# Global attention: places of the service work among the chunks, and its order against scores and exponentials

### What is the reference?

```python
qkv = (X @ W_qkv + b_qkv).reshape(b, l, 16, 3, 64)
Q, K, V = qkv[..., 0, :], qkv[..., 1, :], qkv[..., 2, :]
scores = jnp.einsum('bqhd,bkhd->bhqk', Q, K) / 8 + alibi    # causal: -inf above the diagonal
weights = jax.nn.softmax(scores, axis=-1)
attn = jnp.einsum('bhqk,bkhd->bqhd', weights, V)
x = x + attn.reshape(b, l, 16 * 64) @ W_out + b_out
```

### What was edited?

The steps of the row scores start at chunk 3 and not at chunk 2, and the last of them (`LATE`) is done in chunk 0 of the pair that uses it. The projections lie in chunks 0, 2, 4 and 6, and before in 0 to 3; the other service work moves to other chunks too. TensorE does the service of a chunk ahead of the next chunk's scores, except in chunk 2. ScalarE does the keys ahead of the exponentials of the chunk in chunks 0, 4 and 6. The banks and semaphore values that each piece waits for follow from that; `arow_done` now counts each head, and the functions `summed`, `output`, `inverse_sums` and `added_output` get their bank as an argument.

```diff
-        AT = {2: ROWS[0:1], 3: ROWS[1:3], 4: ROWS[3:5]} | {c: [ROWS[c]] for c in range(5, NCH)}
+        AT = {c: ROWS[c - 3:c - 2] for c in range(3, 7)} | {7: ROWS[4:6], 8: ROWS[6:7], 9: ROWS[7:9], 10: ROWS[9:10], 11: ROWS[10:11]}
+        LATE = ROWS[-1]
...
-                        pe.wait_ge(arow_done, it * 2 + b + 1)
+                        pe.wait_ge(arow_done, it * 4 + 2 * b + j + 1)
...
                     def service(c):
                         g = it + 1
-                        if c == 0:
-                            turn_maxima(it, 1, 0, (avcopy_done, it * 2 + 1))
+                        if c == 0 and not last:
+                            project(g, 1 - q, 0, 0, 1, (arow_done, it * 4 + 2))
+                        if c == 1 and not first:
+                            summed(it - 1, 1, 0, (avcopy_done, it * 2 + 2))
+                        if c == 2:
+                            turn_maxima(it, 1, 1, (arow_done, it * 4 + 2) if last else (alo_done, g * 4 + 1))
                             if not last:
-                                project(g, 1 - q, 0, 0, 1, (avcopy_done, it * 2 + 2))
-                        if c == 1:
-                            if not last:
-                                project(g, 1 - q, 1, 0, 0, (arow_done, it * 2 + 2))
-                            if not first:
-                                summed(it - 1, 1, (avcopy_done, it * 2 + 2) if last else (alo_done, g * 4 + 1))
-                        if c == 2 and not last:
+                                project(g, 1 - q, 1, 0, 0, (alo_done, g * 4 - 1) if first else (arc_done, it * 2))
+                        if c == 3 and not first:
+                            output(it - 1, 0, 1, (arow_done, it * 4 + 4))
+                        if c == 4 and not last:
                             project(g, 1 - q, 0, 1, 0, (alo_done, g * 4 + 2))
-                        if c == 3 and not last:
-                            project(g, 1 - q, 1, 1, 1, (alo_done, g * 4 + 1) if first else (arc_done, it * 2))
-                        if c == 4 and not first:
-                            output(it - 1, 0, (arow_done, it * 2 + 2) if last else (alo_done, g * 4 + 3))
                         if c == 5 and not first:
-                            output(it - 1, 1, (arc_done, it * 2) if last else (alo_done, g * 4 + 4))
-                        if c == 6:
-                            summed(it, 0, (alo_done, g * 4 + 3) if first else (att_done, it * 2 - 1))
-                        if c == 7 and not last:
-                            turn_maxima(g, 0, 1, (alo_done, g * 4 + 4) if first else (att_done, it * 2))
+                            output(it - 1, 1, 1, (att_done, it * 2 - 1))
+                        if c == 6 and not last:
+                            project(g, 1 - q, 1, 1, 0, (alo_done, g * 4 + 3))
+                        if c == 7:
+                            summed(it, 0, 1, (arow_done, it * 4 + 4) if first else (att_done, it * 2))
                         if c == 8 and not last:
-                            values(g, 0, 0, (arc_done, it * 2 + 1))
+                            values(g, 0, 0, (alo_done, g * 4 + 4))
                         if c == 9 and not last:
-                            values(g, 1, 1, (arow_done, g * 2 + 1))
+                            turn_maxima(g, 0, 1, (arc_done, it * 2 + 1))
+                        if c == 10 and not last:
+                            values(g, 1, 0, (avcopy_done, g * 2 + 1))
 
                     for c in range(NCH):
+                        if c != 2:
+                            service(c)
                         for j in range(2):
                             if c + 1 < NCH:
                                 scores(it, q, c + 1, j)
                             elif not last:
                                 scores(it + 1, 1 - q, 0, j)
-                        service(c)
+                        if c == 2:
+                            service(c)
                         steps = [] if last else AT.get(c, [])
                         if len(steps) > 1:
                             row_scores(it + 1, 1 - q, steps[0])
                         weighted(it, q, c)
                         if steps:
                             row_scores(it + 1, 1 - q, steps[-1])
+                        if c == 0 and not first:
+                            row_scores(it, q, LATE)
...
                     for j in range(2):
-                        last = fn(aqm[q][j][D:AUG, half(b)], psum[D:AUG, bank, :], ACT.Copy)
-                    last.then_inc(arow_done, 1)
-
-                def inverse_sums(it, b):
+                        fn(aqm[q][j][D:AUG, half(b)], psum[D:AUG, bank, :], ACT.Copy).then_inc(arow_done, 1)
...
                 def pair(it, q, cols, first=False, last=False):
                     for c in range(NCH):
+                        if c in (0, 4, 6) and not last:
+                            keys(it + 1, 1 - q, c // 2 % 2, c // 4, 1 if c == 0 else 0)
                         for j in range(2):
                             if c + 1 < NCH:
                                 weights(it, q, c + 1, j, cols, first)
                             elif not last:
                                 weights(it + 1, 1 - q, 0, j, cols)
-                        if c == 0:
-                            maxima(it, q, 1, 0)
-                        if not last:
-                            if c < 4:
-                                keys(it + 1, 1 - q, (0, 1, 0, 1)[c], c // 2, (1, 0, 0, 1)[c])
-                            if c == 7:
-                                maxima(it + 1, 1 - q, 0, 1)
                         if c == 1 and not first:
-                            inverse_sums(it - 1, 1)
-                        if c == 6:
-                            inverse_sums(it, 0)
+                            inverse_sums(it - 1, 1, 0)
+                        if c == 2:
+                            maxima(it, q, 1, 1)
+                        if c == 2 and not last:
+                            keys(it + 1, 1 - q, 1, 0, 0)
+                        if c == 7:
+                            inverse_sums(it, 0, 1)
+                        if c == 9 and not last:
+                            maxima(it + 1, 1 - q, 0, 1)
...
                 def pair(it, q, first=False, last=False):
                     for c in range(NCH):
-                        if c < 4 and not last:
-                            parts_of(it + 1, 1 - q, (0, 1, 0, 1)[c], c // 2, (1, 0, 0, 1)[c])
-                        if c == 1 and not first:
+                        if c == 2 and not first:
                             normalised_outputs(it - 1, 1)
-                        if c in (4, 5) and not first:
-                            added_output(it - 1, c - 4)
-                        if c == 6:
+                        if c in (0, 2, 4, 6) and not last:
+                            parts_of(it + 1, 1 - q, c // 2 % 2, c // 4, 1 if c == 0 else 0)
+                        if c == 0 and not first:
+                            row_maximum(it, LATE)
+                        if c in (3, 5) and not first:
+                            added_output(it - 1, c // 4, 1)
+                        if c == 8:
                             normalised_outputs(it, 0)
-                        if c in (8, 9) and not last:
-                            biased_values(it + 1, 1 - q, c - 8, c - 8)
+                        if c in (8, 10) and not last:
+                            biased_values(it + 1, 1 - q, c // 2 - 4, 0)
                         for step in [] if last else AT.get(c, []):
                             row_maximum(it + 1, step)
```

More of the change, by code:

```diff
@@ L633, in weighted, with summed @@
                     last.then_inc(apv_done, 1)
-                def summed(it, b, free):
+                def summed(it, b, bank, free):
                     pe.wait_ge(*free)
@@ L640, in summed, with output @@
                     for j in range(2):
-                        last = mm(psum[rows(j), b, :], ones[:, 0:D], acc[:, b, j, :], start=True, stop=True,
+                        last = mm(psum[rows(j), bank, :], ones[:, 0:D], acc[:, b, j, :], start=True, stop=True,
                                   skip_group_check=True)
                     last.then_inc(asum_done[b], 1)
-                def output(it, b, free, bank=0):
+                def output(it, b, bank, free):
                     pe.wait_ge(*free)
@@ L650, in output @@
                     pe.wait_ge(aon_done[b], it + 1)
-                    mm(psum[:, bank + b, :], awo[:, :], ot[:, half(b)], start=True, stop=True).then_inc(awo_done, 1)
+                    mm(psum[:, bank, :], awo[:, :], ot[:, half(b)], start=True, stop=True).then_inc(awo_done, 1)
                 def pair(it, q, first=False, last=False):
@@ L714, in attn @@
                 pair(it, 1, last=True)
-                summed(it, 1, (att_done, it * 2))
-                output(it, 0, (amax_done, it * NR + NR), 2)
-                output(it, 1, (amax_done, it * NR + NR), 2)
```

(31 more changed lines are left out.)

### What does the profiler show before the change?

How to read it: one execution, slowest core, us unless ns; L and a number is a source line. 1 busy time by engine, 2 the same in 40 slices (tenths; PEclk the granted TensorE clock), 3 DMA queues, 4 the chain that set the end, 5 groups by cost and what they waited for, 6 DMA issues and landing times.

```text
span 3390.9 us, 58685 instructions
## 1 busy us (share of the span) xinstructions
PE 2897.2 (85%) x19136; PEld 1701.2 (50%) x19136; DVE 2047.5 (60%) x4307; ACT 2006.5 (59%) x5037; POOL 1226.8 (36%) x1228
## 2 busy tenths in 40 slices
PE   6887888889888799888988879998898877988888
PEld 4553444466555344445655534444565543444555
DVE  7655555467665555546766555555667655555566
ACT  5664555567666455556766645556676654555666
POOL 3322444433332244443343124445324312444422
PEclk8997999899899799989999989998998998999899
DMA  2000111000000011100000010010001001110000
GB/s 101 1 1 18 34 33 31 1 2 1 30 1 1 19 33 33 31 2 1 1 30 1 1 33 28 24 31 2 1 2 30 1 2 33 32 33 17 2 1 7
DMA packets 41277, 58.28 MB, mean 17 GB/s; under 512 B 9168, under 2 KB 30288, under 8 KB 40784
## 3 DMA queue, kind: packets, MB, share of 16 engines
q1 hardware_dynamic: 41040, 55.21, 5.3%
HBM read 53.09 MB, written 2.10 MB: 16 GB/s over the span
## 4 chain that ended last, share of the span: by engine, by line
PE 57%; ACT 18%; DVE 14%; issue 8%; POOL 1%; SPq 0%; ACTq 0%; DVEq 0%; DMA 0%; POOLq 0%
PE psum L631 5%; ACT psum L814 5%; PE psum L582 4%; PE psum L610 4%; DVE lsq L1207 4%; PE psum L440 4%; ACT akk L887 4%; PE psum L407 3%; PE psum L612 3%; PE psum L481 3%; PE psum L422 3%; PE psum L491 3%; PE psum L380 2%; PE psum L354 2%; PE psum L482 2%
## 5 line engine op out<-in xcount | busy, mean ns | idle before, releaser
L915 ACT ACTIVATE aprobs<-psum,acol 128x512 f32<-128x512 f32 (+3 forms) x768 | 407.8, 577 | 534.2 <-PE psum L612 267.1
L309 POOL TENSOR_TENSOR acc<-acc,aprobs 128x512 f32<-128x512 f32 (+3 forms) x512 | 449.7, 901 | 373.7 <-ACT aprobs L915 373.7
L1207 DVE CUSTOM_DVE_ANT_0 lsq<-psum,arow 128x512 f32<-128x512 f32 (+3 forms) x768 | 396.8, 554 | 292.2 <-PE psum L586 201.5
L269 POOL TENSOR_TENSOR rot<-rot,tsin 128x512 f32<-128x512 f32 x256 | 328.0, 1281 | 640.8 <-DVE tsin L1024 640.8
L814 ACT ACTIVATE psum<-psum,negm 128x128 f32<-128x128 f32 x1024 | 355.8, 361 | 79.9 <-DVE negm L1035 78.6
L278 POOL TENSOR_TENSOR rot<-rot,rn 128x512 f32<-128x512 f32 x256 | 268.0, 1068 | 246.2 <-ACT rn L799 245.7
L631 PE MATMUL psum<-aprobs,v 128*64 128x512 f32 (+3 forms) x1536 | 336.5, 517 | 0.0
L610 PE MATMUL psum<-aqq,akk 128*128 128x512 f32 (+3 forms) x768 | 332.1, 433 | 5.0 <-ACT aqm L895 5.0
L582 PE MATMUL psum<-akk,aqq 64*128 64x512 f32 (+3 forms) x768 | 186.0, 481 | 150.8 <-DVE mz L1207 106.9
L440 PE MATMUL psum<-pt,vw 64*128 64x128 f32 x2048 | 281.9, 283 | 22.0 <-ACT pt L819 22.0
L612 PE MATMUL psum<-aqm,akl 96*128 96x512 f32 (+3 forms) x768 | 280.2, 365 | 0.0
(11 more groups left out here) (132 smaller groups left out, 6316.4 us busy)
## 6 DMA issues: line engine op xcount, KB each, us to landing
arow<-a_rows SPq DMA_DIRECT2D x64, 512.0 KB, 4.8
awq<-a_proj SPq DMA_DIRECT2D x64, 64.5 KB, 1.8
xn<-xt SPq DMA_DIRECT2D x5, 512.0 KB, 3.3
tab<-tables SPq DMA_DIRECT2D x2, 1024.0 KB, 8.8
awv<-a_val SPq DMA_DIRECT2D x32, 64.0 KB, 3.8
abv<-a_bv SPq DMA_DIRECT2D x32, 64.0 KB, 3.8
awo<-a_out SPq DMA_DIRECT2D x32, 64.0 KB, 1.8
out<-x SPq DMA_DIRECT2D x4, 512.0 KB, 2.7
```

The source lines that it names most:

```text
L269: nc.gpsimd.tensor_tensor(r, r, tsin[:, i, :], ALU.add).then_inc((addq_done, addk_done)[i], 1)
L309: nc.gpsimd.tensor_tensor(to, to, new, ALU.add).then_inc(acc_done[j], 1)
L915: fn(aprobs[:, c % 3, j, 0:qn], psum[:, 4 + j, 0:qn], ACT.Exp, bias=acol[:, q, j, kb:kb + 1], scale=D ** -0.5).then_inc(ap_done[j], 1)
L1207: last = nc.vector.tensor_tensor_reduce(junk[:, j, 0:kn], psum[:, 2 + j, 0:kn], arow[:, j, k:k + kn], 1.0, -3e38, ALU.add, ALU.max, accum_ ...
```

### What were the times without the change?

| | |
|---|---|
| time, median of 3 runs | 3400.16 us (3399.16 to 3411.43) |
| profiled execution, its own time | 3392.76 us |
| span of the profile | 3390.9 us |
| mean granted clock of TensorE | 0.931 of full |
| busy, TensorE / its weight loads | 85% / 50% |
| busy, VectorE / ScalarE / GpSimd | 60% / 59% / 36% |

### Did it help?

Change in run time: -4.2%.

| | before | after |
|---|---|---|
| time, median | 3402.55 us (4 runs) | 3260.23 us (4 runs, 3256.01 to 3262.4) |
| ratio, 95% interval | | 0.9576 (0.9554 to 0.9598) |
| span of the profile | 3390.9 us | 3254.2 us |
| TensorE busy, whole span | 2897.2 us | 2838.2 us |
| TensorE not busy (span less busy) | 493.7 us | 416.0 us |

The kernel is 4.2% faster, 142 us. Of the 136.7 us that the span is shorter, 77.7 us are time in which TensorE was not busy and 59.0 us are busy time, although it executes the same number of matmuls.

The account below looks back on a forecast made before the run. TensorE was taken to set the pace in the global attention. Per pair, 4.2 us of waits plus 1.3 of low clock less 1.2 coming back gives 4.3 us, 130 us over about 30 pairs: 3400 - 130 = 3270 us, range 3220 to 3335.

Parts of the forecast that it names:

- TensorE sets the pace, so its waits for VectorE's maxima are what can be won, 4.2 us per pair: Global attention: TensorE busy 232.74 of 260 us; its waits for row maxima and their turning, 25.2 us, should nearly vanish.
- the wait at the turning of the maxima: End of each pair: TensorE waits to turn the second half of the maxima, 5.4 us in the 260 us shown.
- four projections meeting the first row maxima on VectorE: VectorE works at four consecutive key projections while first row scores already queue for it; TensorE waits 19.8 us.
- Two row scores in one chunk give 1.2 us per pair back: Two chunks still hold two row scores each, the second waiting for the first's maximum; estimated loss 1.2 us per pair.
- The waits net 3.0 us per pair, 90 us over 30 pairs: Global attention: 4.2 us of waits won per pair less 1.2 us coming back, over about 30 pairs.
- Low clock costs 1.3 us per pair, some 40 us, and will shrink with the long wait: TensorE's granted clock averages 0.97 over 260 us; the missing 3%, 1.3 us per pair, was counted as won.
- The keys ahead of the exponentials just fit: ScalarE: keys delay exponentials by 2.06 us; first ready 2.7 us after its projection, TensorE has over 2.7 us of other work.

### Why was the prediction right, and where its terms were off?

The kernel became 142 us faster (3402.55 to 3260.23 us), where 130 us (to 3270 us) were forecast. **The main cause is where the service work lies, not its order:** with the projections in chunks 0, 2, 4 and 6, the row scores from chunk 3 on and the last of them in the next pair, VectorE has each row maximum ready nearly in time, TensorE's long wait of 2.13 us per pair goes, and with it the low clock behind it. With the places alone, both orders as before, the kernel took 3240.94 us (ratio 0.9543); with the orders alone it took 3438.06 us (1.0125).

- *TensorE sets the pace, so its waits for VectorE's maxima are what can be won, 4.2 us per pair.* Right. They were 25.2 us between 340 and 600 us, and the wait at the turning of the maxima is gone. The prediction laid the wait on four projections meeting the first row maxima on VectorE. The trace shows that: the maximum that TensorE waited for stood behind a projection on VectorE. But a later start of the row scores alone is no cure: that kernel took 3490.78 us, because the maxima then queue behind an output that VectorE can't normalise until ScalarE delivers (1.81 us), and a wait of 1.87 us stands in the place of the old one.
- *Two row scores in one chunk give 1.2 us per pair back.* The size came out, but not only from where it was put. The three waits that are left are 1.18 us together; the second row scores of the two chunks that hold two wait 0.58 and 0.26 us, and 0.34 us is a row score that waits for the maximum of the chunk before. The prediction took its 1.2 us from no row, so the agreement is partly luck. With the last row score put second into chunk 11 of the pair before, TensorE waited another 1.22 us per pair and the kernel took 3310.15 us.
- *The waits net 3.0 us per pair, 90 us over 30 pairs.* The size per pair is right, the number of pairs is not: only 28 pairs (seven in each of four sequences) prepare a next one, which makes it 84 us. TensorE's idle time in the four attentions fell by 82.1 us.
- *Low clock costs 1.3 us per pair, some 40 us, and will shrink with the long wait.* The mechanism holds, but this term of the sum was too small, by the stretch it was read from: between 340 and 600 us the clock was 0.97, and elsewhere it fell for longer. Over the 10 us behind each of the 28 long waits, what the clock lacks to 1.00 adds up to some 55 us, 1.95 us per wait (an estimate from these windows of the trace of the kernel before). TensorE's busy time in the four attentions fell by 54.8 us, with the same number of matmuls. The mechanism is shown by itself: with two matmuls added in the long wait, nothing moved and no wait removed, the clock between 340 and 600 us stood at 1.00 and the kernel took 3359.23 us, 38 us less than before.
- *The keys ahead of the exponentials just fit.* Right: the first exponential is done at about 469.25 and the scores follow at 469.36 without a wait; in the whole run such waits of the scores are 3.9 us. In the old places the same orders made the scores wait some 0.7 us a pair. But the order was not needed either.

The waits were put some 8 us too high and the clock some 15 us too low. The two errors partly cancel, so the closeness of the sum is in part luck.

That the chip's clock answers to TensorE's activity is also what the Trainium skill says: "the default state is throttled, and activity releases the throttle" (TensorE: Matmul & The Clock Gate, section "What's actually happening"). The trace agrees in the main: a fall to 0.50, that is 1.2 of 2.4 GHz, followed 24 of the 28 long waits before, and 1.00 held between 340 and 600 us where the wait was filled. The section "HAM oscillation — how this bites in real kernels" of that page of the Trainium skill describes a loop that pays for this in every turn; here the filled wait brought 1.35 us per pair on average.

The Trainium skill also calls matmul busy time a bad measure of how close a kernel is to its roofline, because matmuls are pipelined (Perfetto Trace Analysis, opening note). In this case busy time misleads too, but by the clock: the kernel with the later row scores had TensorE busy for 239.41 of 260 us against 232.74 before, and was 2.8% slower, at a mean clock of 0.86 against 0.97.

What stays open: which of the moved places are needed, as the projections were not spread by themselves, with the row scores and the other service work left where they were; whether the orders cost something in the new places (0.9543 without them, 0.9576 with them, the intervals overlap); why four of the 28 long waits were followed by no fall of the clock; and some 0.4 us per pair of the last row score's move.

### What carries over to other kernels?

When the busiest engine waits for a second one, look at what else that second engine has in its queue at that moment, and spread the two kinds of work over the loop; moving one of them only may meet the next busy place, as it did here. Read waits of TensorE together with the granted clock of the microseconds behind them: a wait that pulls the clock down costs more than it lasts. Read the clock over the whole stage, and not only over its steady part.

### What was not expected of the hardware?

Work added to a wait made the kernel faster: two matmuls of 1.98 us per pair, whose result is thrown away, brought 1.15%. And the length of one wait did not tell whether the clock fell behind it. With the later row scores, two waits of 0.85 and 0.73 us within 3 us were followed by some 10 us at 0.50 in 24 of 28 pairs. With the last row score back in the pair before, a lone wait of 1.22 us was followed by 1.00 in 26 of 28 pairs. In the kernel before, four of 28 waits of more than 2 us were followed by 1.00.
